# Patch embedding as three products of rounded halves, in a vision block on one core

**Trace summary.** One profiled execution on the slowest core, in us unless ns is written; L12 is line 12 of the kernel. 1 busy time (PEld: TensorE's weight loads), 2 busy tenths in 40 slices (PEclk: granted clock), 3 DMA queues, 4 the chain that ended last, 5 costly groups with the idle time before them and its releaser, 6 DMA issues.

```text
span 3954.5 us, 89883 instructions
## 1 busy us (share of the span) xinstructions
PE 3183.7 (81%) x28231; PEld 2700.2 (68%) x28232; DVE 2490.5 (63%) x8313; ACT 1965.5 (50%) x5023; POOL 825.1 (21%) x804
## 2 busy tenths in 40 slices
PE   6898899899988889857777777777777777779994
PEld 5677777777777777746666666566666656578884
DVE  4666666666666666646666666666666666656663
ACT  3455555555555555534554444445444445446663
POOL 1100000000000000021111222211112222158785
PEclk8999999999999999968878888888888788889997
DMA  2111100111111110001000000000000000056677
GB/s 70 43 31 31 31 26 27 31 31 31 31 31 31 31 30 25 19 23 27 19 22 24 25 25 25 25 15 22 25 24 25 25 25 24 19 105 102 101 103 148
DMA packets 138826, 150.45 MB, mean 38 GB/s; under 512 B 19633, under 2 KB 122049, under 8 KB 138472
## 3 DMA queue, kind: packets, MB, share of 16 engines
q1 hardware_dynamic: 96904, 107.12, 10.2%
q0 software_dynamic: 40608, 40.93, 6.6%
q10 hardware_dynamic: 1152, 0.80, 0.1%
HBM read 85.03 MB, written 73.47 MB: 40 GB/s over the span
## 4 chain that ended last, share of the span: by engine, by line
PE 54%; DVE 23%; ACT 11%; issue 10%; SPq 1%; DMA 1%; DVEq 1%; POOL 0%; POOLq 0%; ACTq 0%
PE bank L599 7%; PE bank L1108 6%; DVE row_max L1786 5%; PE bank L819 4%; PE bank L979 3%; PE bank L697 3%; PE bank L925 3%; ACT work L1351 3%; PE bank L703 2%; PE bank L625 2%; ACT work_r L1200 2%; PE bank L1127 2%; PE bank L686 2%; DVE work_r L1778 2%; PE bank L879 2%
## 5 line engine op out<-in xcount | busy, mean ns | idle before, releaser
L1218 ACT ACTIVATE work<-bank 99x396 f32<-99x396 f32 x768 | 346.9, 501 | 540.4 <-PE bank L703 539.5
L1786 DVE TENSOR_REDUCE row_max<-bank 99x2 bf16<-99x396 f32 x768 | 401.5, 565 | 111.8 <-PE bank L686 106.9
L1548 POOL TENSOR_TENSOR work_r<-work,work_r 99x384 fp32r<-99x384 f32 x128 | 110.0, 876 | 1461.0 <-ACT work_r L1200 1461.0
L1643 POOL DMA_INDIRECT acc<-work x216 | 338.0, 1565 | 111.1 <-ACT work L1491 58.2
L697 PE MATMUL bank<-work_r 128*99 128x396 f32 x768 | 318.1, 414 | 39.6 <-DVE row_max L1786 29.7
L686 PE MATMUL bank<-work_r 128*99 128x198 f32 x1536 | 262.2, 280 | 88.5 <-DVE row_max L1786 82.3
L703 PEld LDWEIGHTS bank<-neg_ident,row_max 99*99 99x99 bf16 x3072 | 266.2, 127 | 42.6
L1351 ACT ACTIVATE work<-bank 64x256 f32<-64x256 f32 x594 | 227.8, 383 | 117.4 <-PE bank L896 92.0
L599 PE MATMUL bank<-work 128*99 128x192 f32 x1536 | 281.9, 334 | 1.2 <-ACT work L1176 1.2
L686 PEld LDWEIGHTS bank<-work_r 128*99 128x99 f32 x1536 | 177.8, 166 | 146.1 <-DVE row_max L1786 143.5
L819 PE MATMUL bank<-w_qkv_sb,work 97*128 97x384 f32 x396 | 187.9, 606 | 102.8 <-ACT work L1305 102.0
(11 more groups left out here) (239 smaller groups left out, 8046.1 us busy)
## 6 DMA issues: line engine op xcount, KB each, us to landing
work<-in_x SPq DMA_DIRECT2D x64, 588.0 KB
work<-slots SPq DMA_DIRECT2D x216, 97.0 KB
h_dram<-work SPq DMA_DIRECT2D x64, 148.5 KB
work<-h_dram SPq DMA_DIRECT2D x198, 48.0 KB, 2.2
acc<-work SPq DMA_DIRECT2D x198, 48.0 KB
out<-acc SPq DMA_DIRECT2D x4, 2376.0 KB, 20.7
acc<-work POOLq DMA_INDIRECT x216, 3.6
slots<-work,slot_i POOLq DMA_INDIRECT x198
```

The lines of the kernel that those rows point to most:

```text
L1218: act.activation(probs[:, pair_slot(u, p), b, :], bank[4 + b][0:B, 0:2 * SEQ], ACT.Exp)\
L1643: pool.indirect_dma_start(acc[:, :], bass.IndirectOffsetOnAxis(ap=xs[:, r, b, ROW - 1:ROW].bitcast(U32), axis=0), y_x[:, r, b, :], None, c ...
L1786: dve.tensor_reduce(row_max[:, u, b, 2 * p:2 * p + 2], bank[2 + b][0:B, 0:2 * SEQ].rearrange("p (e s) -> p e s", e=2), AX.X, ALU.max).then ...
```

**Timings so far.**

| | us |
|---|---|
| median of 3 runs | 3951.05 |
| lowest and highest | 3944.45, 3956.52 |
| the profiled execution, its own time | 3956.46 |
| the profiled execution, span | 3954.5 |

**Reference program.**

```python
patches = images.reshape(n, N_PATCHES ** 2, INPUT_D)
tokens = jnp.einsum('npi,di->npd', patches, W_map) + b_map
cls = jnp.broadcast_to(class_token[None], (n, 1, HIDDEN_D))
tokens = jnp.concatenate([cls, tokens], axis=1)
tokens = tokens + positional_embeddings(SEQ, HIDDEN_D)[None]
mean = jnp.mean(tokens, axis=(-2, -1), keepdims=True)
var = jnp.var(tokens, axis=(-2, -1), keepdims=True)
x = (tokens - mean) / jnp.sqrt(var + LN_EPS) * ln_w + ln_b
...
att = jax.nn.softmax(jnp.einsum('bshd,bthd->bhst', q, k) / jnp.sqrt(jnp.float32(D_HEAD)), axis=-1)
msa = jnp.einsum('bhst,bthd->bshd', att, v).reshape(n, SEQ, HIDDEN_D)
return tokens + msa
```

**Change tried.** ScalarE now copies all three thirds, rounded to f32r (`patches_hi`), and VectorE subtracts the rounded values from the ones in PSUM (`patches_lo`), third by third. TensorE forms each chunk as three products of f32r: high by high, high by low, low by high. The last third of the transposes waits for VectorE's first subtraction, and the embedding for its third. The two halves of the embedding weights are made once by VectorE at the start, in the part of `w_up_hi` and `w_up_lo` that later holds the last quarter of the up weights; so that quarter is rounded and split after the last embedding.

```diff
+        w_map_hi = w_up_hi[:, 1, PART:PART + PC * D].rearrange("p (c d) -> p c d", c=PC)
+        w_map_lo = w_up_lo[:, 1, PART:PART + PC * D].rearrange("p (c d) -> p c d", c=PC)
...
-        patches_t = take(128, PC, SEQ)
+        patches_hi = take_r(128, PC, SEQ)
+        patches_lo = take_r(128, PC, SEQ)
...
 TensorE, patches_to_columns
                     if n == 2:
-                        pe.wait_ge(s_pt_a, t * 2 + 1)
+                        pe.wait_ge(s_pt_v, t * 3 + 1)
...
             def embed(t, blocks=range(2)):
-                pe.wait_ge(s_pt_a, t * 2 + 2)
-                pe.wait_ge(s_pt_v, t + 1)
+                pe.wait_ge(s_pt_v, t * 3 + 3)
                 for b in blocks:
                     for c in range(PC):
-                        last = pe.matmul(bank[1][0:B, b * D:b * D + D], patches_t[:, c, b * B:b * B + B],
-                                         w_map_sb[:, c, :], start=(b == 0 and c == 0), stop=(c == PC - 1),
-                                         skip_group_check=True)
+                        for n, (lhs, rhs) in enumerate(((patches_hi, w_map_hi), (patches_hi, w_map_lo),
+                                                      (patches_lo, w_map_hi))):
+                            last = pe.matmul(bank[1][0:B, b * D:b * D + D], lhs[:, c, b * B:b * B + B],
+                                             rhs[:, c, :], start=(b == 0 and c == 0 and n == 0),
+                                             stop=(c == PC - 1 and n == 2), skip_group_check=True)
                     last.then_inc(s_emb_ps, 1)
...
 ScalarE
-            def patches_to_columns(t, thirds=(0, 2)):
+            def patches_to_columns(t, thirds=range(3)):
                 for n in thirds:
                     act.wait_ge(s_pt_ps, t * 3 + (n + 1))
-                    act.activation(patches_t[:, 2 * n:2 * n + 2, 2:SEQ], bank[0][:, 0:2 * PATCHES].rearrange(
+                    act.activation(patches_hi[:, 2 * n:2 * n + 2, 2:SEQ], bank[n % 2][:, 0:2 * PATCHES].rearrange(
                         "p (c s) -> p c s", c=2), ACT.Copy).then_inc(s_pt_a, 1)
...
             attend(IMAGES - 2, 0, True, False)
+            act.wait_ge(s_emb_ps, 2 * IMAGES)
+            split_w_up(W_PARTS - 1)
             attend(IMAGES - 1, 1, False, False)
...
 VectorE
+            dve.tensor_copy(w_map_hi, w_map_sb[:, :, :]).then_inc(s_const_made, 1)
+            dve.wait_ge(s_const_made, 1)
+            dve.tensor_tensor(w_map_lo, w_map_sb[:, :, :], w_map_hi, ALU.subtract)
...
-            def patches_to_columns(t):
-                dve.wait_ge(s_pt_ps, t * 3 + 2)
-                dve.tensor_copy(patches_t[:, 2:4, 2:SEQ], bank[1][:, 0:2 * PATCHES].rearrange(
-                    "p (c s) -> p c s", c=2)).then_inc(s_pt_v, 1)
+            def patches_to_columns(t, thirds=range(3)):
+                for n in thirds:
+                    own = slice(2 * n, 2 * n + 2)
+                    dve.wait_ge(s_pt_a, t * 3 + (n + 1))
+                    dve.tensor_tensor(patches_lo[:, own, 2:SEQ], bank[n % 2][:, 0:2 * PATCHES].rearrange(
+                        "p (c s) -> p c s", c=2), patches_hi[:, own, 2:SEQ], ALU.subtract).then_inc(s_pt_v, 1)
...
 VectorE, attend
                 if tokens:
-                    patches_to_columns(t + 2)
+                    patches_to_columns(t + 2, (0,))
                 image_maxima(t, u, 3)
+                if tokens:
+                    patches_to_columns(t + 2, (1,))
                 if heads:
                     image_low_q(t + 1)
                 if tokens:
+                    patches_to_columns(t + 2, (2,))
                     embed(t + 2)
```

More of the change, by code:

```diff
@@ L137, in vit_block @@
         gate_b_sb = sb("gate_b_sb", [T, EXPERTS])
-        w_up_hi = sb("w_up_hi", [K1, 2, KINDS * ROWS], F32R)
-        w_up_lo = sb("w_up_lo", [K1, 2, KINDS * ROWS], F32R)
+        w_up_hi = sb("w_up_hi", [128, 2, KINDS * ROWS], F32R)
+        w_map_hi = w_up_hi[:, 1, PART:PART + PC * D].rearrange("p (c d) -> p c d", c=PC)
+        w_up_lo = sb("w_up_lo", [128, 2, KINDS * ROWS], F32R)
+        w_map_lo = w_up_lo[:, 1, PART:PART + PC * D].rearrange("p (c d) -> p c d", c=PC)
         w_down_sb = sb("w_down_sb", [K1, EX * D])
@@ L282, in vit_block @@
         s_const2 = sem("s_const2")
-        s_expand = sem("s_expand")
+        s_const_made = sem("s_const_made")
         s_setup2 = sem("s_setup2")
@@ L964, in by_kind @@
             def by_kind(w, half, at):
-                return w[:, half, :].rearrange("p (k n) -> p k n", k=KINDS)[:, :, bass.ds(at, INNER)]
+                return w[0:K1, half, :].rearrange("p (k n) -> p k n", k=KINDS)[:, :, bass.ds(at, INNER)]
             def shared_up(g, u):
@@ L1242, in attend @@
                 if tokens:
-                    patches_to_columns(t + 2, (0,))
+                    patches_to_columns(t + 2, (0, 1))
                 if tokens:
@@ L1272, in split_w_up @@
                 act.wait_ge(s_w_part, 32 * n + 32)
-                act.activation(w_up_hi[:, n // 2, (n % 2) * PART:(n % 2) * PART + PART], w_up_part, ACT.Copy)\
+                act.activation(w_up_hi[0:K1, n // 2, (n % 2) * PART:(n % 2) * PART + PART], w_up_part, ACT.Copy)\
                     .then_inc(s_w_hi, 1)
@@ L1277, in _ @@
                 attend(t, t % 2, True, True, before=t >= 1)
-                split_w_up(t)
+                if t < W_PARTS - 1:
+                    split_w_up(t)
             with act.Fori(W_PARTS // 2, IMAGES // 2 - 1) as i:
@@ L1541, in split_w_up @@
                 pool.wait_ge(s_w_hi, n + 1)
-                pool.tensor_tensor(w_up_lo[:, n // 2, at:at + PART], w_up_part, w_up_hi[:, n // 2, at:at + PART],
+                pool.tensor_tensor(w_up_lo[0:K1, n // 2, at:at + PART], w_up_part, w_up_hi[0:K1, n // 2, at:at + PART],
                                    ALU.subtract).then_inc(s_w_lo, 1)
@@ L1555, in _ @@
                     split_w_up(t - 1)
-            image_low_k(W_PARTS)
+            with pool.Fori(W_PARTS, IMAGES) as i:
+                image_low_k(i)
             split_w_up(W_PARTS - 1)
-            with pool.Fori(W_PARTS + 1, IMAGES) as i:
-                image_low_k(i)
+            pool.wait_ge(s_w_lo, W_PARTS)
             pool.wait_ge(s_h1_stored, 16 * IMAGES + 16)
@@ L1650, in _ @@
             steps = [0]
-            dve.memset(patches_t[:, :, 0:2], 0.0)
+            dve.memset(patches_hi[:, :, 0:2].bitcast(F32), 0.0)
+            dve.memset(patches_lo[:, :, 0:2].bitcast(F32), 0.0)
             dve.memset(x_t[HALF:K1, :, :], 1.0)
@@ L1658, in _ @@
             dve.tensor_scalar(neg_ident[:, :], ident_sb[:, :], -1.0, None, ALU.mult)
-            dve.tensor_tensor(embed_add[:, :, :], embed_add[:, :, :], pos_sb[:, :, :], ALU.add).then_inc(s_expand, 1)
-            dve.wait_ge(s_expand, 1)
+            dve.tensor_copy(w_map_hi, w_map_sb[:, :, :]).then_inc(s_const_made, 1)
+            dve.wait_ge(s_const_made, 1)
+            dve.tensor_tensor(w_map_lo, w_map_sb[:, :, :], w_map_hi, ALU.subtract)
+            dve.tensor_tensor(embed_add[:, :, :], embed_add[:, :, :], pos_sb[:, :, :], ALU.add).then_inc(s_const_made, 1)
+            dve.wait_ge(s_const_made, 2)
             dve.wait_ge(s_setup_p, 4)
```

**After the run.** The edit cost 5.6% of the run time.

| | us |
|---|---|
| before, median of 4 runs | 3952.58 (3944.45 to 3956.52) |
| changed, median of 4 runs | 4172.44 (4171.8 to 4175.3) |
| ratio, changed to before | 1.056, 95% interval 1.0542 to 1.0579 |
| profiled executions, span | 3954.5 before, 4170.0 changed |

What follows compares the result with a forecast made beforehand. TensorE was taken to set the image stage's time, 25.4 us an image. A delay of 62 x 2.2 = 136 us, less a few us for products, plus some 3 us for splitting embedding weights, gave 4083 us, range 4040 to 4120.

Steps and rivals of the forecast that it cites:

- The step that held: the wait: Image stage: TensorE waits for VectorE's third subtraction, so the embedding starts 2.2 us later, near 1028.4 instead of 1026.12.
- VectorE's long idle stretch: Image stage: VectorE's idle 4.34 us stands behind the low halves, during the embedding, so it does not hide the delay.
- The other way that it named: Image stage: 36 products take 3.1 us, later waits absorb the stall; 62 x 1.0 us saved, about 3889 us; chance faster 0.06.
- The step that failed: the wait was priced by its length alone: Image stage: 62 images at 2.2 us each make 136 us; nothing after the embedding was seen to give time back.
- A term that was mis-sized: the products: Embedding on TensorE: 36 rounded products at 0.114 us take about 4.1 us against 4.11 us, gaining next to nothing.
- splitting the embedding weights at the start: Start of the kernel: splitting the embedding weights adds some 3 us.
- The late split of the up weights: After the last embedding: splitting the last quarter of the up weights falls beside other work.

**Why the prediction had the right direction and the wrong size.**

The forecast was 4083 us, in a range from 4040 to 4120; measured were 4172.44 us against 3952.58, 5.6% slower.

**The cause.** VectorE's third subtraction is the last of five pieces of work in a row, and TensorE waits for it ahead of the embedding. That wait costs 2.07 us in each image, and in most images it costs a second time: TensorE, having stood idle for 0.76 and then 1.47 us, is granted half of its clock for part of the work that follows, so that a block of 18 products takes up to 3.3 instead of 1.66 to 1.87 us. Of the last 60 distances from one addition of the embedding to the next, 52 have halved clock in them. With the order on VectorE alone changed, so that the embedding came 0.94 us earlier, the kernel took 4017.85 us, 154.6 less, of which only 59 are the 0.94 us of 63 images. With the subtraction taken away and the same number of rounded products kept (the low halves of the patches left out of the sum), the granted clock was 1.00 over 1200 us of the image stage, where it was 0.93 in the changed kernel, and the kernel took 3899.81 us.

**The step that held: the wait.** The prediction summed VectorE's work ahead of the embedding from the durations of its pieces and had the embedding start 2.2 us later. The trace shows 2.07 us (3.87 us from ScalarE's rounding to the embedding, before 1.80), and with the old products put back behind the same wait an image took 27.43 us where the clock stayed up, 2.06 more than the 25.37 of before. It was also right that VectorE's long idle stretch does not hide this: it lies during the embedding, and the embedding was what waited. The other way that it named, later waits that swallow the stall, did not come: even with the full clock an image took 26.76 us, 1.39 more than before.

**The step that failed: the wait was priced by its length alone.** The prediction took the durations of the rest of the image as fixed and looked only for something that gives time back, not for something that takes more. In the changed kernel images follow one another by 26.76 us where the clock falls least; 63 x (26.76 - 25.37) = 88 us is what wait and products make by themselves. The image stage became 193.7 us longer, so the other 106 us or so are mainly the lower clock: more than wait and products together.

The trace of the kernel before had shown this behaviour. In its first images GpSimd's subtraction on the up weights holds up a tiny operation of VectorE, TensorE waits 4.25 us for the maxima, longer than the new waits, and its clock is lower behind that. VectorE's timeline, then TensorE's, then busy time by stretch with the granted clock third from the end:

```profile
82.13 3.83 DVE L1755 SCALAR_TENSOR_TENSOR rstd<-half_y,rstd 99x1 f32<-99x1 f32 x1
```

```profile
87.59 1.13 PE L686 MATMUL bank<-work_r 128*99 128x198 f32 x4 [4.25 <-DVE row_max L1786]
```

```profile
82.00:86.00 4.00, 1.34 (x24) 0.77 (x21) 3.93 (x3) 1.28 (x4) 3.83 (x1) 1.00 0.02 4
87.60:91.20 3.60, 3.60 (x20) 3.39 (x21) 3.05 (x9) 0.50 (x2) 0.00 (x0) 0.53 0.91 260
```

Four products of the scores take 1.13 us there and 0.60 us elsewhere in the same kernel. In the rest of its image stage the granted clock is 1.00, and the new wait moved it off that level:

```profile
300.00:1500.00 1200.00, 1080.50 (x10691) 899.50 (x10689) 778.20 (x2230) 624.43 (x1469) 80.76 (x94) 1.00 0.10 30
```

The Trainium skill, page "TensorE: Matmul & The Clock Gate", section "HAM oscillation — how this bites in real kernels", describes a kernel in which every tile begins at the low clock because TensorE waits ahead of each; this case's trace agrees in kind, with 0.59 and 0.54 of the clock granted behind the wait of two images, though not in each: behind the wait of a third it was 1.00. The same page, section "What's actually happening", has a table with two levels of the clock; the trace agrees, as the mean falls to 0.54 where most of a block lies at the low one.

**A term that was mis-sized: the products.** The prediction put one more rounded product at 0.114 us and 36 at about 4.1 us, no gain over the 4.11 us of the 12 full ones. At the full clock they took 1.87 + 1.64 = 3.51 us, 0.098 us each. It had been priced from four products of the scores that take 0.60 us together, less 0.257 us for one alone. But 0.257 us is the median of many; the first of those four took 0.313 us:

```profile
L686 PE MATMUL bank<-work_r x4: 257/258/313, 1036.5 to 1036.8; 128*99 128x198 f32 x4
```

With that, one more costs (0.60 - 0.313) / 3 = 0.096 us. Without the subtraction and its wait an image took 24.63 us, 0.74 less than before. This error worked against the other one and made the forecast look nearer than it was.

**The parts do not add up.** The subtraction with the old products cost 199.5 us and the products without the subtraction gained 48.5 us; their sum is +151.0 us, and the whole change cost +219.9. Behind the same wait the clock fell in 13 of 60 images with the full products and in 52 of 60 with the rounded ones. That it is the shorter products which leave TensorE less busy, and so more often at the low clock, fits with this and was not shown by a run of its own. The falls also come in a rhythm: in the changed kernel one distance in eight is free of them, regularly. So the place of the wait in that rhythm may count as well, and no run separates the two.

**The smaller terms.** For splitting the embedding weights at the start 3 us were forecast. Its two instructions took 0.75 and 1.36 us on VectorE, and TensorE's first transposes started at 16.96 us instead of 13.90; 0.99 us of that is VectorE's first data, which came that much later in this profile. The late split of the up weights was forecast to fall beside other work, and it does: GpSimd does it at 1866.6 us, 16 us ahead of the last store of the image stage.

**What stays open.** 18.2 of the 215.5 us between the two profiles lie behind the image stage. With the same instructions there, the later stages took 20.0 us more than before in the kernel with the subtraction and the old products, 7.2 us more with the low halves of q moved behind the third subtraction, and only 0.4 us more without the subtraction. What makes the difference is not shown.

**What to carry to other kernels.**

In a stage in which TensorE holds its full clock without a break, a new wait can cost its length and then what the lower clock behind it costs; look in the trace for a place where TensorE already waited and compare the same instructions ahead of it and behind it. Before cheaper products are bought with work on another engine, see at which place of that engine's order the last piece comes: moving one piece of 1 us behind it gave back 155 of the 220 us here. Two parts of a change can cost more together than one by one: here +151.0 us as a sum, +219.9 us together.

**What the runs showed of the hardware.**

Waits of 0.76 and 1.47 us, with 1.37 us of transposes and small products between them, were enough for halved clock in 52 of the last 60 distances from one addition of the embedding to the next. With the low halves of q moved behind the third subtraction the second wait was 0.53 us, and 21 of the 60 had it.

A subtraction of 97x1728 elements on GpSimd, 3.83 us long, kept an operation of VectorE on one element a row waiting for its whole length (3.83 us from 82.13, GpSimd's from 82.11), while the neighbours of the same kind took 0.16 us. The Trainium skill, page "GPSIMD Engine Reference", section "Specifications", lists among the engine's properties that it shares its interfaces to SBUF with VectorE, with contention for some instructions; the trace agrees with those 3.83 us.
